# Clipped attention: the second head pair's band is stored between the first value tiles and read back ahead of the score tiles

### Which function is being tuned?

```python
q, k, v = split_heads(x @ Wq.T), split_heads(x @ Wk.T), split_heads(x @ Wv.T)
sim = jnp.einsum('bid,bjd->bij', q, k) * scale
r = jnp.arange(T)
idx = jnp.clip(r[None, :] - r[:, None], -16, 16) + 16
sim = sim + jnp.einsum('btd,tsd->bts', q, rel_k_table[idx]) * scale
attn = jax.nn.softmax(sim, axis=-1)
out = jnp.einsum('bij,bjd->bid', attn, v) + jnp.einsum('bts,tsd->btd', attn, rel_v_table[idx])
x = _layernorm(x + out.transpose(...) @ Wo.T + bo)
```

### What was edited?

The second pair's spreading and store (`qr` 1, `lay` 1) stood behind the first batch's eight value steps; they now stand behind the fourth. Its skewed read (`skew` 1) stood between tiles 1 and 2, behind the band stores of tiles 0 and 1 in SyncE's list; it now closes the head, ahead of tile 0. All other pairs keep their places.

```diff
     def order(self):
         plan, N = [("init",), ("turn",), ("q", 0), ("k", 0), ("table",), ("rel", 0), ("qr", 0), ("lay", 0), ("skew", 0)], 128
-        plan.extend(("vals", 0, k, hf) for k in range(NT) for hf in range(2))
+        for k in range(NT):
+            plan.extend([("vals", 0, k, 0), ("vals", 0, k, 1)])
+            if k == 1:
+                plan.extend([("qr", 1), ("lay", 1)])
+        plan.append(("skew", 1))
         for n in range(0, N + 14, 2):
             p, first = n // 4, n % 4 == 0
             ahead = n < N and p + 1 < 32
             if first:
-                if ahead:
+                if ahead and p > 0:
                     plan.extend([("qr", p + 1), ("lay", p + 1)])
...
             else:
...
-                if ahead:
+                if ahead and p > 0:
                     plan.append(("skew", p + 1))
```

### What does the profiler show before the change?

One profiled execution on the slowest core, in us unless ns is written; L12 is line 12 of the kernel. 1 busy time (PEld: TensorE's weight loads), 2 busy tenths in 40 slices (PEclk: granted clock), 3 DMA queues, 4 the chain that ended last, 5 costly groups with the idle time before them and its releaser, 6 DMA issues.

```text
span 2206.4 us, 44963 instructions
## 1 busy us (share of the span) xinstructions
PE 1989.3 (90%) x17759; PEld 1178.1 (53%) x17759; DVE 1457.9 (66%) x2871; ACT 1105.7 (50%) x1932; POOL 819.8 (37%) x1161
## 2 busy tenths in 40 slices
PE   7888789999878999998998899999799999999889
PEld 3343566666644454554665444445455666666446
DVE  5775688878778777773655785121677676767474
ACT  2665356555513444555322466222576675757433
POOL 3654434333127748442001421000535345453033
PEclk8999999999999999999999999999999999999999
DMA  3430111111234434210202320000565564656152
GB/s 123 143 116 2 30 30 30 27 33 26 76 101 131 136 90 141 77 34 20 87 1 64 98 82 11 33 0 1 166 207 176 181 207 140 210 165 186 52 116 59
DMA packets 184425, 199.15 MB, mean 90 GB/s; under 512 B 55970, under 2 KB 153046, under 8 KB 179734
## 3 DMA queue, kind: packets, MB, share of 16 engines
q1 hardware_dynamic: 184214, 196.27, 30.0%
HBM read 93.53 MB, written 92.08 MB: 84 GB/s over the span
## 4 chain that ended last, share of the span: by engine, by line
PE 36%; DVE 6%; ACT 5%; issue 3%; DMA 2%; POOL 1%; SPq 1%; DVEq 0%; ACTq 0%; POOLq 0%
PE PS L2184 5%; PE PS L373 4%; PE PS L2440 3%; PE PS L2456 3%; PE PS L2428 3%; ACT AR L2603 3%; PE PS L2025 3%; PE PS L2012 3%; PE PS L2015 2%; PE PS L648 1%; PE PS L2815 1%; PE PS L2796 1%; PE PS L2794 1%; DVE AR L2521 1%; DMA AR<-ZD 1%
## 5 line engine op out<-in xcount | busy, mean ns | idle before, releaser
L1334 ACT ACTIVATE AR<-PS 128x1024 f32<-128x1024 f32 x160 | 162.4, 1023 | 122.7 <-PE PS L1085 121.7
L770 ACT ACTIVATE AR<-PS 128x1024 f32<-128x1024 f32 x160 | 162.5, 1023 | 92.3 <-PE PS L579 45.2
L1189 DVE TENSOR_REDUCE AR<-PS 128x2 f32<-128x768 f32 (+1 forms) x192 | 160.0, 865 | 45.5 <-PE PS L1064 22.9
L2603 ACT ACTIVATE AR<-PS,AR 128x512 f32<-128x512 f32 x256 | 173.7, 686 | 30.3 <-DVE AR L2521 29.7
L2659 POOL TENSOR_TENSOR RA<-AR,RA 128x288 f32<-128x288 f32 x128 | 88.0, 697 | 270.2 <-DVE RA L2532 139.6
L2521 DVE TENSOR_REDUCE AR<-PS 128x2 f32<-128x1024 f32 x128 | 156.8, 1225 | 13.6 <-DVE PS L2518 0.9
L2428 PE MATMUL PS<-AR 64*128 64x200 f32 (+2 forms) x1280 | 145.1, 350 | 2.5 <-ACT AR L2603 1.8
L1892 POOL TENSOR_TENSOR AR<-AR 128x1024 f32<-128x1024 f32 x32 | 75.5, 2358 | 172.7 <-DVE AR L1745 172.7
L2440 PEld LDWEIGHTS PS<-CC,AR 64*128 64x128 f32 x2048 | 77.5, 140 | 95.2 <-issue 76.6
L2440 PE MATMUL PS<-CC,AR 64*128 64x64 f32 x2048 | 91.9, 229 | 35.5 <-ACT AR L2587 14.1
L2428 PEld LDWEIGHTS PS<-AR 64*128 64x128 f32 x1280 | 109.9, 191 | 5.4 <-ACT AR L2603 2.2
(11 more groups left out here) (368 smaller groups left out, 5002.3 us busy)
## 6 DMA issues: line engine op xcount, KB each, us to landing
ZD<-RC SPq DMA_DIRECT2D x32, 1152.0 KB
AR<-ZD SPq DMA_DIRECT2D x32, 640.0 KB
ZP<-AR SPq DMA_DIRECT2D x128, 160.0 KB, 2.5
SP<-AR SPq DMA_DIRECT2D x40, 384.0 KB, 2.6
AR<-SP SPq DMA_DIRECT2D x128, 96.0 KB
RA<-SP SPq DMA_DIRECT2D x32, 384.0 KB
SP<-AR SPq DMA_DIRECT2D x40, 256.0 KB, 2.9
RC<-RC SPq DMA_DIRECT2D x64, 130.0 KB
```

Source lines behind the costliest of these rows:

```text
L770: e.activation(self.PT[m % 6], C.PS[:, 2 * s:2 * s + 2, :], ACT.Exp).then_inc(S["s_turned"].sem, 1)
L1189: i = e.tensor_reduce(nm[:, :, 4 * up + q:4 * up + q + 1], src[:, :, a:a + wd], AX, ALU.max, negate=True)
L1334: e.activation(self.PT[m % 6], C.PS[:, 2 * s:2 * s + 2, :], ACT.Exp).then_inc(S["s_turned"].sem, 1)
L2603: i = e.activation(self.PP[n % 5][:, hh, 16:528], C.bank[2 * (n % 2) + hh], ACT.Exp, bias=self.NMX[n % 4][:, hh:hh + 1], accum_out=self.DE ...
```

### What were the times without the change?

| | |
|---|---|
| median of 3 runs | 2208.58 us |
| profiled execution | 2208.14 us, span 2206.4 us |
| PE busy | 1989.3 us, 90% |
| DVE busy | 1457.9 us, 66% |
| ACT busy | 1105.7 us, 50% |
| POOL busy | 819.8 us, 37% |
| DVE idle ahead of the band's add, L2518, for PE | 16.9 us, 54 times |
| DVE idle ahead of the same add, for the skewed read | 8.9 us, 4 times |
| first and last start of that add | 1557.2 and 2052.2 us |

### What did the forecast say?

The second pair's store and skewed read were taken to bound the attention's start: 2208.6 - 4.5 = 2204.1 us, less some tenths of gain absorbed again, the merge a microsecond either way; forecast 2204.5 us, range 2200.5 to 2209.5.

### What happened to the run time?

About level: a run takes 0.26% less time than it did.

The kernel after takes 2205.48 us, the median of 20 runs (2200.74 to 2212.92); the kernel before takes 2210.88 us in its 20 runs (2206.02 to 2217.15). The ratio is 0.9974, with a 95% interval of 0.9966 to 0.9983: 0.26% faster, some 5.7 us (5.4 by the two medians). The profiled execution of after took 2202.36 us.

What follows compares the result with a forecast made beforehand.

Steps and rivals of the forecast that it cites:

- The cause of the gain: Start of the clipped attention: the second pair's store and skewed read set the pace; tile 4's add waits 5.91 us.
- The size at tile 4: With the band in time, tile 4's add begins some 5.2 us earlier, of which the exponential can take about 4.5.
- the shift should mostly last to the end: Rest of the loop behind tile 4: nothing else is anchored to a fixed time, so 4.5 us last, less some tenths.
- the start from which it was counted: Time of the whole kernel before, taken as 2208.6 us, from which the 4.5 us were subtracted.
- The chances: Whole kernel: faster by over 0.2% 0.44, within 0.2% 0.46, slower by over 0.2% 0.10.
- The place of the read: Second pair's skewed read: leaves near 1560.5, takes 4.8 us, perhaps 6 beside the band stores, lands at 1565.3 to 1566.5.
- The slower store: Second pair's store: took 6.2 us beside two band stores, the first pair's alone 4.2; the band stores now come later.
- The merge: Layer before: its last output product comes later on TensorE, first band forward, last norm back; a microsecond either way.
- The way to the slower side: Last norm ends 3 us or more later, delaying tile 0; third pair's read becomes the next wait; ends at 2210 us.

### Why was the prediction right, and the step that missed?

All times of steps here are counted from the start of the output product that opens the last eight steps of the layer before (1529.48 us in the trace before, 1531.56 after). The way these eight steps are interleaved with the first steps of the clipped attention is called the merge.

**The cause of the gain was right.** The kernel takes 0.26% less (0.9974, 0.9966 to 0.9983) because the store of the second head pair's band leaves some 5 us earlier, so that the skewed read behind it lands before VectorE needs it for tile 4. In the trace before, tile 4's band add stood 5.91 us waiting for that read; after the change it waits 0.64 us, for its scores. With the store alone moved forward and the read left at its old place the kernel took 2203.37 us beside 2209.73 for the kernel before, a ratio of 0.9971 (0.9956 to 0.9986), and tile 4's add came 4.76 of the change's 5.20 us earlier.

**The size at tile 4 was right.** The prediction took the end of tile 4's scores as the new bound and said that the add comes 5.2 us earlier and its exponential 4.5. The add came 5.20 us earlier; the exponential went from 1573.47 - 1529.48 = 43.99 to 1571.02 - 1531.56 = 39.46 us, 4.53 earlier. The store was to leave 4 to 5 us earlier and left 5.19 earlier; it took the 4.2 us that were read off the first pair's, though not for the reason given, as told below.

**The step that missed: "the shift should mostly last to the end ..., less some tenths that are absorbed again".** It did not shrink behind tile 4, it grew, from 4.42 us at tile 5 to 6.58 at tile 7. The term left out was TensorE's clock. The late band kept TensorE idle for 6.68 us ahead of the transposes of tile 2, and behind that its granted clock was 0.57 over 8 us; the score products of tiles 6 and 7 took 2.08 and 2.01 us instead of 1.14 and 1.11. With the change the idle time was 2.21 us and the clock stayed at 1.00. That this is the clock and not the transfers was shown on the kernel before: with 28 matmuls filling the gap, and the band as late as ever (a wait of 5.90 us), the products took 1.14 and 1.12 us and tile 7's add came 7.45 us behind tile 5's, against 9.63 before and 7.47 after. So at tile 7 the sum reads 4.4 us of shift behind the wait and 2.2 us of clock. By the Trainium skill, "TensorE: Matmul & The Clock Gate", Part 1, the array's default is half rate and activity releases it; this trace agrees, with 1.00 from 1569 to 1573 us, when the idle time began, 0.50 from 1577 to 1581, and 1.00 again from 1585 to 1589, after products had run from 1577.37 on.

**What is left at the far end is known less well.** 6.16 us were left at the layer's last add. In between the lead was 7.45 us at tile 12, of which 1.2 us are the trace of before being late there: two kernels with the band as late as before, the read alone moved and 20 matmuls in the gap, reached tile 12 1.11 and 1.03 us earlier than it. Some 1.3 us were then lost again up to the end. With the gap filled the last add came 2.0 us earlier than in the kernel before, 1.3 to 3.2 us earlier than in the four traces with a late band whose clock fell. The steps up to tile 7 rest on one trace for each kernel too, but there the kernels repeat each other closely: the way from tile 5's add to tile 7's took 9.63 to 9.68 us in all four with a late band whose clock fell.

**That the forecast came within 1 us is in part luck.** 2204.5 us were forecast and 2205.48 measured, but beside a kernel before of 2210.88 in these runs and not 2208.58. By medians the gain was 5.4 us where 4.1 were forecast, and the start from which it was counted lay 2.3 us too low. The chances leaned the other way by a hair, 0.46 on a change within 0.2% and 0.44 on a faster kernel.

**The place of the read: its effect was overrated by leaving it in one sum with the store's.** The prediction let the read leave near 1560.5 because both transfers were moved, and did not price them apart. Apart, the read's place is worth 0.3 to 0.4 us at tile 4: with the store at its old place and the read issued directly behind it, tile 4's add came at 42.25 us where it is at 42.16 in the kernel before (42.57 with the same merge). In the kernel before the band stores in SyncE's list did not hold the read back, its own store did: it had not landed. With the store early they did hold it, by 2.96 us, but tile 4's scores hid all but 0.44. The whole-kernel time of the run with the read alone moved, 0.998 (0.9957 to 1.0003), can't tell this from the whole gain; the trace does. The Trainium skill, "DMA: Bandwidth & Descriptors", under "Rules for kernel authors", advises to issue a transfer early, compute, and wait late; the trace agrees and adds which transfer, since in a chain of two (store 4.2 us, read 4.3 to 4.8) only the first could be moved with effect.

**The slower store was put down to the wrong thing.** The prediction explained 6.2 us against the first pair's 4.2 by two band stores beside it. In two kernels in which it left at 32.16 us, it took 5.57 us with the two band stores beside it and 5.31 with none of them issued yet; leaving at 25.94 us, in the kernel after, it took 4.20. So in that pair of kernels the band stores cost 0.26 us, and most of the difference goes with the time at which the store left. What slows it there stays open; the traces name one candidate, a packet of the instruction queue beside it, which is told at the end.

**The merge was rightly put near nothing.** "A microsecond either way" was said. It measured 0.06 us at tile 0's add. Alone it gave a ratio of 0.9989 (0.9974 to 1.0005), with tile 4's add 0.41 us later, because it delays the second pair's store by 1.03 us; the transfers moved with the merge of before gave 0.9977 (0.9962 to 0.9991), with tile 4's add 5.26 us earlier.

**The way to the slower side did not come about.** The last norm of the layer before was to end 3 us or more later and delay tile 0: its last part started 2.3 us later (at 21.76 us instead of 19.50), and tile 0's add only 0.06. The third pair's read, whose store was not moved (it left at 39.87 us before and 39.95 after), was to become the next wait. It left at 44.72 us and tile 8's add at 49.96 did not wait for it. The fourth pair's read still holds tile 12 for 1.23 us (1.97 before); five such waits are left over the layer, 2.9 us in all.

### What carries over to other kernels?

When a store to DRAM and its read back feed the start of a pipeline, follow the chain back to the first transfer and ask what that one waits for; here it stood behind value steps on GpSimd whose results were not needed for more than 20 us (they end near 1559 us in the trace before, and the first product that takes them starts at 1587.82), and the place of the second transfer hardly mattered. When a wait that leaves TensorE idle for several microseconds is removed, look at the granted clock of the stretch behind it: here it gave back 2.2 us beside the 4.4 of the wait. And where single runs of a whole program spread over 0.5% (2206.02 to 2217.15 us before), a change of 5 us is explained from one stage, counted from a fixed step just ahead of it: add 0 of all eight traces lies within 0.06 us there while their spans differ by up to 12. Keep close to that step; a hundred tiles later kernels that should agree differed by a microsecond and more.

### What did the runs show of the hardware?

- The clock does not follow from the length of the last gap alone. TensorE waited the same 2.21 us ahead of tile 2's transposes in the kernel after, with the store alone moved, and with the transfers moved but the old merge. In the first the products kept their length; in the other two tile 6's score product took 2.09 and 2.00 us, tile 7's 1.36 and 1.56. With the old merge the granted clock was 0.84 over the 4.5 us from 41 us on and 0.88 over the next 8; with the store alone moved it was 0.82 and 0.89. Why it held in one and not in the others is open; such a difference is worth about 1.3 us, and tile 7's add shows it: 7.47 us behind tile 5's in the first, 8.72 and 8.74 in the others. So part of the 2.2 us of clock can be lost again with the wait gone.
- One and the same store of 1152 KB took 4.20 us up to the issue of its read in the kernel after, 5.31 with the read alone moved, 5.57 with the merge alone changed, 6.23 in the kernel before, and 6.44 and 6.12 in it with the 20 and the 28 matmuls. In all five slow cases one packet of the instruction queue (0.02 MB) moves in the stretch of the store. In the three kernels that issue it early there is no such packet (4.20 and 4.19 us in the two whose read follows directly), nor beside the first pair's store in any of the eight traces (4.2 us each). So packet and slow store go together in all of these; that the packet is the cause is not shown by a run.
- Ahead of and behind the layer, where nothing was changed, single executions differ by more than the effects taken apart here: the output product from which times are counted starts between 1527.57 and 1532.99 us, and from the last add to the end of the span it is 152.2 to 155.6 us in the eight traces.
